# A routed adapter kernel: the second adapter loaded in four pieces, later adapters split in pairs of chunks, other warming matmuls, ten x buffers

### Which function is being tuned?

```python
# x: (128, 32, 512) f32, itok_B_3_7: (128,) int32 in 3..7, L0_cond_weight: (8, 512, 512) f32
w = weight[adapter_ids]
x = x + jnp.einsum('bsi,boi->bso', x, w)
```

### What was edited?

Rank 1 gets semaphores of its own, one for each chunk. Its load becomes four DMAs of 256 KB: ACT now splits x 1 first, waits for `ranks_ready`, reads the adapter number, issues chunk 0, splits x 2, issues chunks 1 and 2, splits x 3, issues chunk 3. On DVE the four `add_one` of rank 1 (one for each chunk) stand together behind the lo of x 4. The lo parts of rank 0 and of x 0 come ahead of the rank table and of the `max`. There are two buffers of raw weights; the loads of ranks 2 to 7 come five tiles ahead of the tile in `NEEDED_FROM` (at t = 1, 5, 10, 14, 19, 23, all under a condition), and their chunks are split in pairs, at the two steps that begin two tiles ahead of it (rank 2 at t = 4 and 5, rank 3 at 8 and 9, rank 4 at 13 and 14). There are ten buffers of x. The warming groups are 10, 6, 4 and 10 matmuls.

```diff
-X_BUFS = 6
+X_BUFS = 10
 XT_BUFS = 4
-W_BUFS = 3
+W_BUFS = 2
+NEEDED_FROM = (0, 1, 6, 10, 15, 19, 24, 28)
@@
-WARM_UPS = (8, 6, 2, 18)
+WARM_UPS = (10, 6, 4, 10)
@@
+        w1_loaded = [sem(f"w1_loaded{c}") for c in range(CHUNKS)]
@@ def wait_w_loaded(eng, rank, c):
             if rank == 0:
                 eng.wait_ge(w0_loaded[c], 16)
+            elif rank == 1:
+                eng.wait_ge(w1_loaded[c], 16)
             else:
-                loads_into_buffer = rank // W_BUFS + (rank % W_BUFS != 0)
-                eng.wait_ge(w_loaded[rank % W_BUFS], 16 * loads_into_buffer)
+                eng.wait_ge(w_loaded[rank % W_BUFS], 16 * (rank // W_BUFS))
@@ def weight_steps(t):
             if t == 0:
                 return [(1, c) for c in range(CHUNKS)]
-            rank, c = (t - 1) // CHUNKS + 2, (t - 1) % CHUNKS
-            return [(rank, c)] if rank < ADAPTERS else []
+            return [(j, c) for j in range(2, ADAPTERS) for c in range(CHUNKS) if t == NEEDED_FROM[j] - 2 + c // 2]
+
+        def weight_loads(t):
+            return [j for j in range(2, ADAPTERS) if t == NEEDED_FROM[j] - 5]
@@ ACT
+            def load_rank_1(a, c):
+                act.dma_start(w_raw[1][:, c, :], w_t[bass.ds(a, 1), :, c, :].rearrange("a p o -> (a p) o")
+                              ).then_inc(w1_loaded[c], 16)
+
             def load_rank(j):
                 n = j % W_BUFS
                 k = act.value_load(sorted_key[0:1, j:j + 1], min_val=0, max_val=MAX_KEY)
-                if j >= W_BUFS:
-                    act.wait_ge(w_lo_ready, (j - W_BUFS) * CHUNKS + CHUNKS)
+                act.wait_ge(w_lo_ready, (j - W_BUFS) * CHUNKS + CHUNKS)
                 act.dma_start(w_raw[n][:, :, :], w_t[bass.ds(k & (KEY - 1), 1), :, :, :].rearrange("a p c o -> (a p) c o"),
-                              cond=k >= KEY if j >= W_BUFS else None, max_dma_last_dim=4 * D).then_inc(w_loaded[n], 16)
+                              cond=k >= KEY, max_dma_last_dim=4 * D).then_inc(w_loaded[n], 16)
@@ split_weight
-                act.wait_ge(w_plus_one, j + CHUNKS if j else c + 1)
+                act.wait_ge(w_plus_one, 2 * CHUNKS + j - 1 if j > 1 else CHUNKS * j + c + 1)
@@
             split_weight(0, 3)
+            split_x(1)
             act.wait_ge(ranks_ready, 1)
-            load_rank(1)
-            split_x(1)
+            second = act.value_load(sorted_key[0:1, 1:2], min_val=0, max_val=MAX_KEY) & (KEY - 1)
+            load_rank_1(second, 0)
             split_x(2)
-            load_rank(2)
+            load_rank_1(second, 1)
+            load_rank_1(second, 2)
             split_x(3)
+            load_rank_1(second, 3)
@@ the loop over t
-                if t % CHUNKS == 1 and t // CHUNKS + W_BUFS < ADAPTERS:
-                    load_rank(t // CHUNKS + W_BUFS)
+                for j in weight_loads(t):
+                    load_rank(j)
@@ DVE
-            nc.vector.max(sorted_key[0:1, :], keys[0:1, :]).then_inc(ranks_ready, 1)
             dve.wait_ge(constants_ready, CONSTANTS["identity"])
             for c in range(CHUNKS):
                 add_one(0, slice(c, c + 1))
-            split_weight(0, 0)
+            for c in range(CHUNKS):
+                split_weight(0, c)
+            split_x(0)
             dve.wait_ge(slots_summed, 2)
             nc.vector.tensor_copy(rank_of_tile[0:1, :], rank_ps).then_inc(tables_ready, 1)
-            split_weight(0, 1)
-            split_weight(0, 2)
-            split_x(0)
-            split_weight(0, 3)
+            nc.vector.max(sorted_key[0:1, :], keys[0:1, :]).then_inc(ranks_ready, 1)
@@ the loop over t
                 split_x(t + LEAD)
+                if t == 0:
+                    for c in range(CHUNKS):
+                        add_one(1, slice(c, c + 1))
                 for j, c in weight_steps(t):
-                    if c == 0:
+                    if j > 1 and c == 0:
                         add_one(j, slice(0, CHUNKS))
                     split_weight(j, c)
```

### What did one profiled run look like?

One profiled execution on the slowest core, in us unless ns is written; L12 is line 12 of the kernel. 1 busy time (PEld: TensorE's weight loads), 2 busy tenths in 40 slices (PEclk: granted clock), 3 DMA queues, 4 the chain that ended last, 5 costly groups with the idle time before them and its releaser, 6 DMA issues.

```text
span 108.2 us, 2335 instructions
## 1 busy us (share of the span) xinstructions
PE 100.8 (93%) x450; PEld 81.0 (75%) x450; DVE 53.6 (50%) x109; ACT 56.8 (53%) x103; POOL 43.3 (40%) x54
## 2 busy tenths in 40 slices
PE   5899976999999999999999999999999999999960
PEld 3447755888888888888888888888888888888840
DVE  0579935694775581568563675447444222220000
ACT  5028207474982891399475939555748443422220
POOL 6517000413675376046735554444443444540000
PEclk9999999999999999999999999999999999999997
DMA  0866896996899899846857674756276747434333
GB/s 20 254 213 175 259 354 128 378 282 203 255 338 377 257 333 365 283 130 231 237 172 242 193 248 140 248 185 198 69 254 212 197 135 225 140 121 124 103 97 97
DMA packets 25150, 22.92 MB, mean 212 GB/s; under 512 B 3264, under 2 KB 20160, under 8 KB 25136
## 3 DMA queue, kind: packets, MB, share of 16 engines
q1 hardware_dynamic: 19536, 9.58, 32.2%
q0 software_dynamic: 2528, 7.80, 19.5%
q10 hardware_dynamic: 3072, 5.37, 15.0%
HBM read 17.30 MB, written 8.91 MB: 242 GB/s over the span
## 4 chain that ended last, share of the span: by engine, by line
PE 79%; DMA 7%; SPq 5%; issue 2%; ACT 2%; ACTq 2%; DVE 1%; DVEq 0%
PE out_ps L501 78%; DMA x_raw<-in_x 5%; SPq L171 3%; DMA ids_i<-in_ids 2%; SPq L165 1%; ACT out_tile L320 1%; ACTq L175 1%; ACTq L165 1%; ACT xt_hi L294 1%; DVE is_own L374 0%; PE earlier_ps L479 0%; DVE seq_of L385 0%; PE out_ps L485 0%; DVE masked L380 0%; PE out_ps L483 0%
## 5 line engine op out<-in xcount | busy, mean ns | idle before, releaser
L269 POOL DMA_INDIRECT out<-out_tile,row_of x30 | 37.8, 1260 | 48.3 <-ACT out_tile L320 44.1
L501 PE MATMUL out_ps<-w_hi,xt_hi 128*128 (+1 forms) x136 | 53.2, 391 | 1.6 <-ACT xt_hi L294 1.5
L501 PE MATMUL out_ps<-w_lo,xt_hi 128*128 (+1 forms) x136 | 53.0, 389 | 0.0
L421 DVE TENSOR_TENSOR xt_lo<-x_raw,xt_hi 128x512 fp32r<-128x512 f32 x34 | 23.5, 692 | 31.6 <-ACT xt_hi L294 31.5
L501 PE MATMUL out_ps<-w_hi,xt_lo 128*128 (+1 forms) x136 | 36.4, 389 | 0.0
L320 ACT ACTIVATE out_tile<-out_ps 128x512 f32<-128x512 f32 x34 | 20.2, 595 | 21.7 <-PE out_ps L501 18.6
L501 PEld LDWEIGHTS out_ps<-w_hi,xt_hi 128*128 128x128 f32 x136 | 25.5, 188 | 8.0 <-issue 1.9
L501 PEld LDWEIGHTS out_ps<-w_hi,xt_lo 128*128 128x128 f32 x136 | 25.5, 188 | 5.3
L501 PEld LDWEIGHTS out_ps<-w_lo,xt_hi 128*128 128x128 f32 x136 | 25.5, 188 | 5.2
L313 ACT ACTIVATE w_hi<-w_raw 128x512 fp32r<-128x512 f32 x32 | 19.5, 625 | 15.0 <-DVE w_raw L412 15.0
L294 ACT ACTIVATE xt_hi<-x_raw 128x512 fp32r<-128x512 f32 (+1 forms) x35 | 21.4, 615 | 10.7 <-DMA x_raw<-in_x 10.0
(11 more groups left out here) (61 smaller groups left out, 10.2 us busy)
## 6 DMA issues: line engine op xcount, KB each, us to landing
x_raw<-in_x SPq DMA_DIRECT2D x130, 64.0 KB, 2.3
w_raw<-in_weight ACTq DMA_DIRECT2D x7, 1024.0 KB
w_raw<-in_weight ACTq DMA_DIRECT2D x2, 256.0 KB, 4.2
w_raw<-in_weight SPq DMA_DIRECT2D x2, 256.0 KB, 4.7
out<-out_tile ACTq DMA_DIRECT2D x8, 64.0 KB, 1.9
out<-out_tile SPq DMA_DIRECT2D x8, 64.0 KB, 1.9
out<-out_tile,row_of POOLq DMA_INDIRECT x30, 3.6
x_raw<-in_x POOLq DMA_DIRECT2D x4, 64.0 KB, 2.3
```

Of the source, the lines that this page charges most:

```text
L269: nc.gpsimd.indirect_dma_start(out=out_rows, out_offset=bass.IndirectOffsetOnAxis(ap=row_of[:, t:t + 1], axis=0), in_=out_tile[n][:, :], i ...
L421: nc.vector.tensor_tensor(xt_lo[t % XT_BUFS][:, :, :, :], x_raw[t % X_BUFS][:, :, :, :].rearrange("p m c r -> p c m r"), xt_hi[t % XT_BUFS ...
L501: return nc.tensor.matmul(out_ps[n][:, :], left[k][:, c, :, :].rearrange("p m r -> p (m r)"), right[:, bass.ds(rank, 1), c, :].rearrange(" ...
```

### What were the times without the change?

| | |
|---|---|
| median of 3 runs | 110.11 us (110.0 to 110.58) |
| profiled execution's own time | 109.95 us |
| its span | 108.2 us |
| mean granted TensorE clock over the span | 0.994 |
| PE busy | 100.8 us (93%), 450 matmuls |
| DVE, ACT, POOL busy | 53.6, 56.8, 43.3 us |
| DMA | 22.92 MB, mean 212 GB/s |

### What was predicted before the run?

PE bounds the kernel, unbroken from 17.13 us, so only the first three tiles can gain. Tile 2 moves from 17.13 to 15.63, plus 0.11 for its late second matmul: 1.6 us; 109.95 - 1.6 = 108.4 us, range 107.7 to 109.3.

### Faster or slower?

New time over old: 0.9851, so faster.

| | before | changed |
|---|---|---|
| median of runs | 110.06 us (6 runs) | 108.66 us (6 runs) |
| profiled execution's own time, its span | 109.95, 108.2 | 108.61, 107.0 |
| ratio, 95% interval | | 0.9851 (0.9821 to 0.9881) |

The change makes the kernel 1.5% faster; forecast were 108.4 us in a range of 107.7 to 109.3.

The account below looks back on a forecast made before the run.

Parts of the forecast that it names:

- The main term: Ahead of tile 2: without rank 1's load in flight x 2 lands at 13.3 us, the pause goes, tile 2 at 15.63.
- The term for the rank table: Ahead of tile 1: the later table write costs 0.2 us, bounds zero and 0.3; rival of no price: 108.0, 8%.
- The step to tile 1: PE from tile 0 to tile 1: start at 12.80 us, not 12.59, set by table write, rank read and decode.
- the tail behind PE unchanged: End of the kernel: one copy and the last stores behind PE's last matmul take as long as before.
- 67 + 8 + 6.5: Chances behind a gain over 0.55 us: forecast 67%, no table price 8%, half of the late pieces' 13%.
- The split schedule: Ranks 2 to 4, tiles 9, 13, 18: splits wait for weights at about 29, 40, 53 us, over 2 us of cover each.
- the bound of 7.2 us: Later ranks: a weight load takes up to 7.2 us; one of more than 9.5 us would use up the cover.
- The late pieces: Rival at tile 5: rank 1 pieces taking 6 to 7 us block ACT and DVE, pause 0.7 to 1.7 us, 109.1 to 110.0, 13%.
- the slow bound: Rank 1 ahead of tile 5: last piece landing at 21.0 us, hi of x 5 at 23.3, cover only 0.3 us.
- The clock: Rival from tile 0: fewer warming matmuls leave TensorE at half pace, total 110.6 to 111.7 us, chance 6%.
- Small pieces: Rank 1's load: four pieces against the 1 MiB rule; an estimated 6 us more if fixed 2 us parts did not overlap.
- Ten buffers, warming: Whole kernel and start: ten x buffers give nothing; new warming groups do not move tile 0, set by its x.

Follow-up runs that it names:

- the crossed experiments: Changed kernel with rank 1 loaded late in one 1 MB DMA, ratio to before 0.9827; changed kernel with four pieces issued early, 0.9985.
- the early and the late load: Rank 1 issued ahead of the split of x 1 in four pieces, ratio 0.9985, against issued behind ranks_ready in one piece, 0.9827.
- five variants: Changed kernel with one late piece; six x buffers; these two plus early rank read; old warming groups; early store-number reads with earlier ranks 3 and 4: ratios 0.9827 to 0.9873.
- the one late piece: Changed kernel with rank 1 loaded by one 1 MB DMA at the place of the first piece, behind ranks_ready: ratio to before 0.9827.
- the table at 8.7 us: Changed kernel with the rank table written behind the lo of chunk 0 of rank 0, as before: ratio 0.9836.
- only the load moved: Kernel before with rank 1's one-piece load issued behind the hi of x 2 and rank 2's behind the hi of x 4: ratio 1.0079.
- four early pieces: Changed kernel with max ahead of the first additions and all four rank 1 pieces issued before the split of x 1: ratio 0.9985.
- the early read, one piece and six buffers: Changed kernel with early table, PE reading tile 1's rank ahead of chunk 2 of tile 0, rank 1 in one DMA, six x buffers: ratio 0.9873.
- the later pieces: Changed kernel with all four pieces of rank 1 issued behind the hi of x 3: ratio 0.9865.

### Why the prediction held, point by point

The main term, the pause ahead of tile 2, was right in size and in cause. The term for the rank table had the right number by luck, the tail was taken for fixed and was not, and behind tile 2 it is x that comes late, not the weights that the forecast watched.

**The pause ahead of tile 2** went for the reason given: x 2 landed by 13.08 (forecast 13.3), and the crossed experiments tie it to the time of the load alone. That the weights in flight were the cause, and not the loads of x by themselves, is settled by the early and the late load with the same loads of x, and by the queue shares from 13 to 16 us.

**The step to tile 1** had the right number, 12.80 against 12.71, and a wrong reason, so the number was luck. The forecast gave 0.2 us to the table being written later. With the table at 8.7 us tile 1 started at 12.65: its place costs 0.1 us at most. What counts is that the sequencer comes to the read only behind the lo of x 0 (11.4), starts it at 11.5 and needs 1.2 us from there to the first matmul of tile 1, at 12.71.

**The sum.** PE gained 1.69 us where 1.6 was forecast. The step that failed is "the tail behind PE unchanged": it is a chain on ACT and not a fixed length, and took 0.54 us back in this execution. Hence 108.61 and not 109.95 - 1.69 = 108.26. It is not the change that lengthens it: five variants have the old tail of 0.42 to 0.47 us, and one of them, with the one late piece, took 108.21 us in its profile. The forecast's bounds had no term for this spread of about 1 us. Its chance of 86% for a gain of over 0.55 us is also more than its parts, 67 + 8 + 6.5, make.

**The split schedule** was costed at nothing, which is right for the changed kernel and misses what it does: without it the moved load costs 0.8% where it should give 1.5%. The forecast had the cover of ranks 2 to 4 step by step, but never asked what the old schedule would do with the new load. Its times came out close: rank 2 issued at 21.12 (forecast 22) and added at 30.21 (29), rank 3 at 32.27 (33) and 40.82 (40), rank 4 at 44.57 (46) and 54.14 (53). But the reason is another. The forecast has these steps wait for the weights; in the profile DVE waits for none of the three, and each addition follows the lo of an x at once:

```profile
53.53 0.69 DVE L433 TENSOR_TENSOR xt_lo<-x_raw,xt_hi 128x512 fp32r<-128x512 f32 x1 [5.06 <-ACT xt_hi L303]
54.14 0.69 DVE L424 TENSOR_TENSOR w_raw<-w_raw,identity 128x512 f32<-128x512 f32 x1
```

The last bytes of the three loads moved before 27, 38 and 51 us, at most 5.9, 5.7 and 6.4 us after their issue, so the bound of 7.2 us holds here. What comes late is x, and the forecast had no term for that behind tile 2. In a bad execution it takes all of the cover of tiles 17 and 18. A load can still take longer than the bound: rank 2 in the kernel before with only the load moved, beside rank 1, was waited for until 9.2 us after its issue.

**The late pieces.** The rival named the right place, tile 5, and the right mechanism, ACT in order behind the hi parts of rank 1. The wrong party was late: x 4, which rank 1 now delays as it delayed x 2 before. It lands at 17.56 and 18.87 beside pieces issued from 12.4 and 12.2 us, and at 16.86 where they are issued from 13.28. It costs 0 to 0.4 us. The cover against late pieces was larger than 0.3 us: with the last piece added at 21.49, behind the slow bound of 21.0, 0.33 us of it are left. From there to the end of the hi of x 5 it is 1.96 us (23.45) and not the forecast's 2.3, for three of the four hi parts were done by then.

**The clock.** The forecast rightly gave it little chance and no effect on the gain. It used one pause, 1.5 us ahead of tile 2, after which the matmuls kept the full pace (tile 2 took 2.86 us). Behind the pauses of 2.4 us (four early pieces) and 2.5 us (only the load moved) the clock fell, to granted clocks of 0.59 and 0.53 in the stretches behind them, at a cost of 1.6 us each. By the Trainium skill (TensorE: Matmul & The Clock Gate, section HAM oscillation) waits between groups of matmuls bring the half clock back. These two pauses agree with it; the one of 1.5 us did not bring it down, but the page's example has waits of 3 to 5 us, so that pause is no case against it as the forecast took it.

So part of the worth of the change may be that it takes away a pause from which the clock can fall. Six of the 70 executions of the kernel before took 112.0 to 113.2 us, with a mean granted clock of 0.983 to 0.985, as the two profiled executions with the fall have (0.985); none of the 13 of the changed kernel took over 110.44. That fits, but no such execution of the kernel before was profiled, 13 are too few to tell none from six in 70, and the kernel with the early read, one piece and six buffers, without that pause in its profile, had one of 112.36 at 0.981.

**Small pieces.** The rule for DMAs of at least 1 MiB (Trainium skill, DMA: Bandwidth & Descriptors, section Rules for kernel authors) was weighed and set aside. One piece gave 0.9827 and four gave 0.9851 and 0.9903, with overlapping intervals: a loss by small pieces isn't shown, nor is any gain by them. The 2 us for each DMA that the prediction took from the page's section on one DMA are stated there for DMAs issued by GpSimd, and rank 1 is issued by ACT; the pieces of 256 KB took 3.5 to 5.5 us each from issue to landing in the changed kernel, one beside the other, and no sum of fixed parts shows.

**Ten buffers, warming**: nothing, as forecast. For the buffers the reason was half right: no tile needed them, but SP doesn't run further ahead either, since it issues hardly faster than PE computes.

### What carries over to other kernels?

A load that nobody needs soon should not be issued beside one that somebody waits for; cutting it up did not help here, moving it did. After moving it, look at what stood behind it in the same in-order queues: a split scheduled for its old arrival turns into the next pause. An instruction that comes late behind a load need not have waited for it: look at what stood ahead of it on its engine, and at when the queue moved its last bytes. And a tail of copy, issue and table read on one engine is only a constant while it is faster than what feeds it, so it has to be costed as a chain, with a spread.

### What did the hardware show beside this?

TensorE's clock rose at different times in executions with the same warming. The last group of ten matmuls took 2.32 us in the changed kernel, 1.66 in the one with one late piece and 1.41 in the kernel before with the new groups, all with the groups 10, 6, 4 and 10. In the earlier trace rows the pace doubles at about 7.9 us. In the changed kernel's profile the ten matmuls of the last group ran at the low pace to the end, and so did the first two of tile 0; stretches (length, PE, PEld, DVE, ACT and POOL busy, clock, DMA share, GB/s) show 7 matmuls of 256 columns in 1.3 us where there were 14 before:

```profile
8.00:9.30 1.30, 1.30 (x7) 0.68 (x5) 1.30 (x3) 1.19 (x4) 1.30 (x3) 1.00 0.51 151
```

The column of the clock says 1.00 here as well, and in this kernel 20 warming matmuls came ahead of that group and not 16. The 0.4 us lost in tile 0 (its ninth matmul at 11.70 and not at 11.31) were swallowed by the waits ahead of that matmul and of tile 1.

Beside the store issues at the end there is an instruction load of 16 KB; the entry of its queue between 100.3 and 102.2 us in the changed kernel, then in the one with six buffers:

```profile
q8 instruction: 1, 0.02, 4.7%
```

```profile
q8 instruction: 1, 0.02, 3.2%
```

Of 16 engines over 1.9 us these are 1.4 and 1.0 us, and the second issues of the tile on ACT took 1.09 and 0.35 us. The length of the load does not decide it: with the later pieces it is again 3.2% of 1.9 us (102.3 to 104.2), and the issue there took 1.07 us. What holds the issue is open.
